# A group-normalise, shift and blur kernel on 8 cores: twelve single-tile stores in place of eight, and tile 1 normalised ahead of the squares of tile 4

## Chip, cores and metric

One Trainium2 chip, all 8 cores, each with its own share of the batch and channels. The metric is the device time in microseconds of the slowest core, as the median of several runs.

## Reference

```python
# x: 32 x 384 x 64 x 64 float32; 48 positions of 8 channels each
def _gn(v, G=32, eps=1e-5):            # over 12 channels x 64 x 64
    ...
    return ((g - m) / jnp.sqrt(s + eps)).reshape(v.shape)

def _L0_conv_ref(inp, offset):         # offset: 48 x 2, near multiples of 16
    off_round = jax.lax.stop_gradient(jnp.round(offset))
    out = _displace(inp, off_round.astype(jnp.int32))   # shift, zeros come in
    frac = offset - off_round
    ...
    kern = jnp.exp(-(dx * dx + dy * dy) / (2.0 * SIGMA ** 2))   # 3 x 3
    kern = kern / jnp.sum(kern, axis=(1, 2), keepdims=True)
    ...                                # depthwise 3 x 3 convolution
    return out

x = x + _L0_conv_ref(_gn(x), L0_conv_offset)
```

## The kernel before

Each core holds 12 tiles of 128 partitions x 4096 float32 (2,048 KB), a whole image in each partition; all of them stay in SBUF and are updated in place. SyncE issues the 12 loads on one DMA queue, then the stores on the same queue, in a fixed order; tile 11 takes the last slot, whose load waits until tile 1, which is normalised into that slot, has had its row taps. VectorE (four tiles) and ScalarE (eight tiles: a pass for the mean, a pass for the squares) make the statistics; TensorE sums them over the groups in six rounds. ScalarE then normalises a tile into `work`, and VectorE blurs it: two row taps and three column taps, the last of which adds into the tile (tiles 2 and 5 have their row taps on TensorE). A store waits for `blurred` of every tile of its group, and the groups of before are [0, 1], [4], [2], [3], [7, 8], [5], [9, 10] and [6, 11]. VectorE and ScalarE follow the fixed programs `run_on_plan`.

Of the kernel before, what the change touches and what calls it, by code (L numbers as in the profile page):

```python
# [23 lines left out]
B, C, H, W = 32, 384, 64, 64  # L24
HW = H * W
# [16 lines left out]
PIECE = 512  # L42
# [14 lines left out]

STORE_ORDER = [0, 1, 4, 2, 3, 7, 8, 5, 9, 10, 6, 11]

STORES = [[0, 1], [4], [2], [3], [7, 8], [5], [9, 10], [6, 11]]  # L60
assert [t for group in STORES for t in group] == STORE_ORDER

TENSOR_ROWS = [2, 5]
# [59 lines left out]
def norm_shift_blur(nc, x, plan_row, out):  # L123
# [40 lines left out]
    with ctx:  # L164
# [88 lines left out]
        def pieces_of(t):  # L253
            return tiles[:, slot(t), :].rearrange("p (n e) -> p n e", e=PIECE)
# [37 lines left out]

        def parts(t):

            return 2 if t in TENSOR_ROWS else 1

        def normed_parts(t):

# [10 lines left out]
        def wait_rows(engine, t, third=-1):  # L309

            if t in TENSOR_ROWS:
                engine.wait_ge(tensor_rows, THIRDS * TENSOR_ROWS.index(t) + third % THIRDS + 1)
            else:
                engine.wait_ge(rows_done, VECTOR_ROWS.index(t) + 1)
# [120 lines left out]
        def _(act):  # L435
# [20 lines left out]
            def square_pass(t):  # L456
                n = SCALAR_STATS.index(t)

                act.wait_ge(means_done, n + 1)
                nc.scalar.activation(unread[:], tiles[:, slot(t), :], ACT.Square, bias=nmean_i[:, t:t + 1],  # L460
                                     accum_out=m2_i[:, t:t + 1], saturate=False).then_inc(squares_done, 1)

            def root(t):

                act.wait_ge(var_summed, rank(t) + 1)
                nc.scalar.activation(std[:, t:t + 1], var_ps[:, 0:1], ACT.Sqrt,  # L466
                                     bias=tapsum2_eps[:, t:t + 1], scale=tapsum2[:, t:t + 1]).then_inc(std_done, 1)
# [34 lines left out]
            def run_on_plan():  # L502
                exps()
                mean_pass(0)
                square_pass(0)
                act.wait_ge(ready, TAPS_READY)
                root(0)
                normalise(0)
                mean_pass(3)
                square_pass(3)  # L510
                mean_pass(4)
                root(1)
                square_pass(4)
                normalise(1)
                mean_pass(6)
                root(2)
                square_pass(6)
                normalise(2, 0)
                normalise(2, 1)
                root(4)  # L520
                normalise(4)
                mean_pass(7)
                square_pass(7)
                normalise(2, 2)
                mean_pass(8)
                square_pass(8)
                root(5)
                mean_pass(10)
                normalise(5, 0)
                normalise(5, 1)  # L530
                root(3)
                normalise(3)
                root(7)
                square_pass(10)
                normalise(7)
                root(8)
                normalise(8)
                normalise(5, 2)
                mean_pass(11)
                square_pass(11)  # L540
                for t in LAST_TILES:
                    root(t)
                    normalise(t)
# [29 lines left out]
        def _(dve):  # L573
# [63 lines left out]
                                                  batch_of[rows, source, :].unsqueeze(2).broadcast_to(  # L637
                                                      [HALF, BATCHES, to_end - to_first])).then_inc(masks_done, 1)

            def tile_stats(t, halves=(0, 1)):  # L640

                n = VECTOR_STATS.index(t)
                count = HW // PIECE
                for half in halves:
                    if half == 0:
                        dve.wait_ge(loaded[t], 16)
                        if n:

                            dve.wait_ge(pieces_done, n * (count + 1))
                    for i in range(half * count // 2, (half + 1) * count // 2):  # L650
                        nc.vector.bn_stats(pieces[:, i, :], pieces_of(t)[:, i, :]).then_inc(pieces_done, 1)  # L651
                if halves[-1] == 1:

                    dve.wait_ge(pieces_done, n * (count + 1) + count)
                    if n:

                        dve.wait_ge(vector_stats, 2 * n)
                    nc.vector.bn_aggr(mean_var[:], pieces[:].rearrange("p n s -> p (n s)")).then_inc(pieces_done, 1)  # L658

                    dve.wait_ge(pieces_done, (n + 1) * (count + 1))  # L660
                    nc.vector.tensor_scalar(nmean_i[:, t:t + 1], mean_var[:, 0:1], -1.0, None,
                                            ALU.mult).then_inc(vector_stats, 1)
                    nc.vector.tensor_scalar(m2_i[:, t:t + 1], mean_var[:, 1:2], float(HW), None,  # L663
                                            ALU.mult).then_inc(vector_stats, 1)
# [52 lines left out]
            taps_taken = [0]  # L717
            taken = {}

            STEPS = {1: [(0, 0), (1, 0), (2, 0)], 2: [(0, 0), (1, 0), (0, 1), (1, 1), (2, 0), (2, 1)]}  # L720

            def row_tap(t, nth):
                n, cols = VECTOR_ROWS.index(t), W - SHIFT[t][1]
# [21 lines left out]

            def column_tap(t, step, source, rows, reach):

                nth, part = STEPS[parts(t)][step]
                tap = (0, -1, 1)[nth]
                first, end = part * (H - rows) // parts(t), (part + 1) * (H - rows) // parts(t)  # L750
                if part == parts(t) - 1:
                    end = H
                lo, hi = max(0, -tap, first), min(end, H - rows - tap)
                y = image(t)[:, lo:hi, 0:reach]
                b = source[:, lo + tap:hi + tap, 0:reach]
                if nth == 0:
                    ins = nc.vector.tensor_tensor(y, b, y, ALU.add)  # L757
                else:

                    dve.wait_ge(col_taps, taken[nth - 1, part])  # L760
                    ins = nc.vector.scalar_tensor_tensor(y, b, ratio[:, (tap + 1) // 2, 2 * t + 1:2 * t + 2], y,  # L761
                                                         ALU.mult, ALU.add)
                if nth < 2:
                    ins.then_inc(col_taps, 1)
                    taps_taken[0] += 1
                    taken[nth, part] = taps_taken[0]
                else:
                    ins.then_inc(blurred[t], 1)

            def blur(t, between=None):  # L770

                between = between or {}
                row_steps = 2 if t in VECTOR_ROWS else 0
                for k in range(row_steps + 3 * parts(t)):
                    if k < row_steps:
                        row_tap(t, k)
                    else:  # L780
                        nth, part = STEPS[parts(t)][k - row_steps]
                        if nth == 0:

                            wait_rows(dve, t, part + 1)
                        column_tap(t, k - row_steps, rowblur(t), SHIFT[t][0], seen(t))
                    for do, what in between.get(k, ()):
                        do(what)

            def run_on_plan():
                zero_edge(0)  # L790
                zero_edge(1)
                zero_edge(2)
                make_diagonals(2)
                tile_stats(1)
                spread(0)
                tile_stats(2, [0])
                finish(0)
                tile_stats(2, [1])
                blur(0, {2: [(zero_edge, 4)]})
                spread(1)  # L800
                tile_stats(5, [0])
                finish(1)
                tile_stats(5, [1])
                blur(1, {0: [(spread, 2)], 1: [(free_last_slot, 1)], 2: [(finish, 2)], 3: [(spread, 3)]})
                finish(4)
                blur(4)
                tile_stats(9)
                blur(2, {2: [(finish, 5), (zero_edge, 5), (zero_edge, 3), (zero_edge, 7), (make_diagonals, 5)],
                         3: [(spread, 4)], 4: [(finish, 3)]})
                blur(3, {0: [(finish, 7)], 1: [(zero_edge, 8)]})  # L810
                blur(7, {0: [(finish, 8)]})
                blur(8)
                blur(5, {2: [(zero_edge, 9), (zero_edge, 10), (zero_edge, 6), (zero_edge, 11)], 4: [(spread, 5)]})
                finish(9)
                blur(9, {4: [(finish, 10)]})
                blur(10, {2: [(finish, 6)]})
                blur(6, {0: [(finish, 11)]})
                blur(11)
# [28 lines left out]
            def blur_general(t):  # L847
# [35 lines left out]
                step(nc.vector.scalar_tensor_tensor(b, wide(t, 0)[:, :, 1:1 + W], ratio[:, 1, 2 * t:2 * t + 1], b,  # L883
                                                    ALU.mult, ALU.add))
                assert done[0] == base + GENERAL_STEPS
                for k in range(3 * parts(t)):
                    column_tap(t, k, b, 0, W)

            def run_off_plan():
# [119 lines left out]
```

## Time and profile before

| | before |
|---|---|
| median of 3 runs | 152.93 us (152.65 to 153.09) |
| profiled execution: time | 153.13 us |
| profiled execution: span of the slowest core (core 5) | 151.3 us |
| spans of the 8 cores | 148.8 to 151.3 us |
| busy, core 5: VectorE / ScalarE / TensorE | 114.3 / 87.5 / 51.8 us |
| the data queue, core 5 | 2880 packets, 50.37 MB, 95.9% of 16 engines' span |
| HBM read / written, core 5 | 25.21 / 25.17 MB |
| last VectorE instruction (tile 11), core 5 | begins at 136.10 us, 1.28 us in the chain |
| stores of two tiles | 4, of 4096 KB, 14.6 us median from issue to landing |
| stores of one tile | 4, of 2048 KB, 12.1 us median from issue to landing |

The span runs from a core's first to its last instruction; the time of a run also holds what lies around it. A DMA share is the mean share of a stretch in which the core's 16 DMA engines worked on packets; a packet is booked with its end, so that a short stretch can show more than 1. "L757" is line 757 of the kernel.

### The profile page before, as it was taken

To read this page: it belongs to the slowest core of one execution; us is meant where nothing else is said; L and a number is where in the kernel's file an instruction comes from. 1 tells how busy PE (TensorE), PEld (TensorE's weight loads), DVE (VectorE), ACT (ScalarE), POOL (GpSimd) and SP (SyncE) were. 2 spreads that over 40 slices of the span, in tenths; PEclk is the share of its full clock that TensorE was granted. 3 is DMA by queue.
4 is the path that set the end of the run, shared out by engine and by line. 5 is a ranking of instruction groups with operands and counts; after the bars stand their busy time and mean duration, and the time that the engine had idled before them with its cause. 6 is when DMAs were issued, how large, how long until landed. Compare 5 with 4: busy or idle time off the path is not lost.

```text
span 151.3 us, 960 instructions; the slowest of 8 cores (148.8 to 151.3 us)
## 1 busy us (share of the span) xinstructions
PE 51.8 (34%) x274; PEld 33.5 (22%) x274; DVE 114.3 (75%) x194; ACT 87.5 (58%) x76; POOL 0.2 (0%) x4
## 2 busy tenths in 40 slices
PE   0000003200420424399999146999423320000000
PEld 0000003200420424334445144555223320000000
DVE  5004895899979699869999999999998689993000
ACT  0303970499979989499997979679802345000000
POOL 0000000000000000000000000000000000000000
PEclk9999999999999999999999955699965555555555
DMA  3999999999999999999999999999699899989893
GB/s 102 340 262 312 310 346 342 338 346 346 329 342 338 355 342 346 333 336 307 355 398 420 364 329 346 355 355 351 247 407 394 286 351 353 407 294 398 303 390 156
DMA packets 2889, 50.45 MB, mean 333 GB/s; under 512 B 321, under 2 KB 322, under 8 KB 322
## 3 DMA queue, kind: packets, MB, share of 16 engines
q1 hardware_dynamic: 2880, 50.37, 95.9%
q14 instruction: 5, 0.04, 0.1%
q8 instruction: 2, 0.03, 0.1%
q10 hardware_dynamic: 2, 0.00, 0.0%
HBM read 25.21 MB, written 25.17 MB: 333 GB/s over the span
## 4 chain that ended last, share of the span: by engine, by line
DVE 48%; DMA 26%; issue 8%; PE 3%; ACT 3%; SPq 2%; DVEq 0%
DMA tiles<-x 26%; DVE tiles L761 18%; DVE tiles L757 9%; DVE pieces L651 6%; DVE work L736 6%; DVE work L742 5%; PE nmean_ps L362 2%; ACT work L490 2%; SPq L328 2%; PE var_ps L355 1%; ACT shift L473 1%; DVE scale L690 1%; DVE mean_var L658 1%; DVE apart L681 0%; DVE apart L678 0%
## 5 line engine op out<-in xcount | busy, mean ns | idle before, releaser
L460 ACT ACTIVATE unread<-tiles,nmean_i 128x4096 fp8e4<-128x4096 f32 x8 | 29.6, 3704 | 0.2
L453 ACT ACTIVATE unread<-tiles 128x4096 fp8e4<-128x4096 f32 x8 | 28.8, 3603 | 0.1
L761 DVE SCALAR_TENSOR_TENSOR tiles<-work,ratio,tiles 128x1568 f32<-128x1568 f32 (+11 forms) x18 | 20.5, 1136 | 0.6
L651 DVE BATCH_NORM_STATS2 pieces<-tiles 128x6 f32<-128x512 f32 x32 | 19.5, 677 | 0.8 <-DMA tiles<-x 0.8
L761 DVE SCALAR_TENSOR_TENSOR tiles<-rowblur_ps,ratio,tiles 128x1472 f32<-128x1472 f32 (+7 forms) x10 | 17.4, 1750 | 0.1
L490 ACT ACTIVATE work<-tiles,shift,scale 128x1024 f32<-128x1024 f32 (+4 forms) x15 | 16.6, 1124 | 0.4
L362 PE MATMUL nmean_ps<-nmean_i,mask 128*64 128x1 f32 x100 | 8.2, 224 | 23.2 <-issue 17.9
L736 DVE SCALAR_TENSOR_TENSOR work<-work,ratio 128x1568 f32<-128x1568 f32 (+5 forms) x9 | 10.4, 1159 | 4.7 <-ACT work L490 4.3
L399 PE MATMUL rowblur_ps<-work,diagonal 128*128 128x512 f32 (+1 forms) x24 | 13.3, 637 | 1.5 <-DVE tiles L761 1.5
L362 PEld LDWEIGHTS nmean_ps<-nmean_i,mask 128*64 128x64 f32 x100 | 7.7, 182 | 24.1 <-issue 18.6
L403 PE MATMUL rowblur_ps<-work,diagonal 128*128 128x512 f32 (+1 forms) x24 | 12.5, 607 | 0.0
L401 PE MATMUL rowblur_ps<-work,diagonal 128*128 128x504 f32 (+1 forms) x24 | 12.4, 600 | 0.0
L355 PE MATMUL var_ps<-var_i,mask 128*128 128x1 f32 x16 | 4.6, 357 | 18.2 <-DVE var_i L683 14.4
L466 ACT ACTIVATE std<-var_ps,tapsum_eps,tapsum 128x1 f32<-128x1 f32 x12 | 4.1, 345 | 11.1 <-PE var_ps L362 11.0
L742 DVE SCALAR_TENSOR_TENSOR work<-work,ratio 128x1504 f32<-128x1504 f32 (+5 forms) x9 | 10.0, 1115 | 0.2
L757 DVE TENSOR_TENSOR tiles<-work,tiles 128x1568 f32<-128x1568 f32 (+5 forms) x9 | 9.9, 1096 | 0.3
L355 PE MATMUL nmean_ps<-nmean_i,mask 128*128 128x1 f32 x6 | 1.4, 294 | 25.0 <-DVE m_i L663 25.0
L473 ACT ACTIVATE shift<-nmean_g,scale 128x1 f32<-128x1 f32 x12 | 3.5, 290 | 9.8 <-DVE scale L690 9.8
L757 DVE TENSOR_TENSOR tiles<-rowblur_ps,tiles 128x1536 f32<-128x1536 f32 (+2 forms) x5 | 8.5, 1707 | 0.1
L355 PEld LDWEIGHTS var_ps<-var_i,mask 128*128 128x128 f32 x16 | 4.0, 310 | 18.8 <-DVE var_i L683 14.9
L362 PE MATMUL var_ps<-var_i,mask 128*64 128x1 f32 x80 | 6.4, 244 | 3.0 <-ACT std L466 2.0
L603 DVE TENSOR_TENSOR frac<-tiles 128x24 f32<-128x24 f32 x1 | 0.2, 184 | 9.0 <-issue 9.0
(50 smaller groups left out, 52.1 us busy)
## 6 DMA issues: line engine op xcount, KB each, us to landing
tiles<-x SPq DMA_DIRECT2D x11, 2048.0 KB, 40.0
out<-tiles SPq DMA_DIRECT2D x4, 4096.0 KB, 14.6
out<-tiles SPq DMA_DIRECT2D x4, 2048.0 KB, 12.1
tiles<-x SPq DMA_DIRECT2D x1, 2088.0 KB, 10.6
work<-plan_row ACTq DMA_DIRECT2D x1, 0.6 KB
```

The lines of the kernel that those rows point to most:

```text
L362: last = nc.tensor.matmul(to[HALF * h:HALF * (h + 1)], mask[:, MASKS.index(groups), sh, :], src[:, st:st + 1], start=(n == 0 and not toget ...
L399: nc.tensor.matmul(to[:, :, 0:seen(t)], diagonal[:, 0], by_rows(flat, 1, t)[:, y, 0:seen(t)], start=True, stop=False)
L401: nc.tensor.matmul(to[:, :, 0:cols - 1], diagonal[:, 2], by_rows(flat, 1, t)[:, y, 1:cols], start=False, stop=False)
L403: last = nc.tensor.matmul(to[:, :, 0:seen(t)], diagonal[:, 1], by_rows(flat, 0, t)[:, y, 0:seen(t)], start=False, stop=True)
L453: nc.scalar.activation(unread[:], tiles[:, slot(t), :], ACT.Identity, scale=-1.0 / HW, accum_out=nmean_i[:, t:t + 1], saturate=False).then ...
L460: nc.scalar.activation(unread[:], tiles[:, slot(t), :], ACT.Square, bias=nmean_i[:, t:t + 1], accum_out=m2_i[:, t:t + 1], saturate=False). ...
L490: nc.scalar.activation(by_rows(normed_flat(t), 1, t)[:, at:at + height, 0:W - cols], image(t)[:, first:first + height, cols:W], ACT.Identi ...
L651: nc.vector.bn_stats(pieces[:, i, :], pieces_of(t)[:, i, :]).then_inc(pieces_done, 1)
L736: nc.vector.scalar_tensor_tensor(to, left, ratio[:, 0, 2 * t:2 * t + 1], at, ALU.mult, ALU.add).then_inc(near_tap, 1)
L742: nc.vector.scalar_tensor_tensor(b, by_rows(flat, 1, t)[:, :, 1:cols], ratio[:, 1, 2 * t:2 * t + 1], b, ALU.mult, ALU.add).then_inc(rows_d ...
L757: ins = nc.vector.tensor_tensor(y, b, y, ALU.add)
L761: ins = nc.vector.scalar_tensor_tensor(y, b, ratio[:, (tap + 1) // 2, 2 * t + 1:2 * t + 2], y, ALU.mult, ALU.add)
```

## The change

Every tile gets a store of its own, issued in the same order, when its own blur is done; the order of the tiles in `out` stays. ScalarE normalises tile 1 before it makes the squares of tile 4, and not after. On VectorE the last column tap of tile 1 is made in two halves (one instruction more), the statistics of tile 5 are cut after three of their eight pieces and not after four, and the small steps of rounds 2 and 3 of the statistics move by one tap.

```diff
-STORES = [[0, 1], [4], [2], [3], [7, 8], [5], [9, 10], [6, 11]]
+STORES = [[t] for t in STORE_ORDER]
...
         def parts(t):
 
-            return 2 if t in TENSOR_ROWS else 1
+            return 2 if t in TENSOR_ROWS or t == 1 else 1
...
                 mean_pass(4)
                 root(1)
+                normalise(1)
                 square_pass(4)
-                normalise(1)
                 mean_pass(6)
...
-            def tile_stats(t, halves=(0, 1)):
+            def tile_stats(t, first=0, end=HW // PIECE):
...
-            STEPS = {1: [(0, 0), (1, 0), (2, 0)], 2: [(0, 0), (1, 0), (0, 1), (1, 1), (2, 0), (2, 1)]}
+            WHOLE = None
+
+            def steps_of(t):
+
+                if t == 1:
+                    return [(0, WHOLE), (1, WHOLE), (2, 0), (2, 1)]
+                if parts(t) == 1:
+                    return [(0, WHOLE), (1, WHOLE), (2, WHOLE)]
+                return [(0, 0), (1, 0), (0, 1), (1, 1), (2, 0), (2, 1)]
...
             def column_tap(t, step, source, rows, reach):
 
-                nth, part = STEPS[parts(t)][step]
+                nth, part = steps_of(t)[step]
                 tap = (0, -1, 1)[nth]
-                first, end = part * (H - rows) // parts(t), (part + 1) * (H - rows) // parts(t)
-                if part == parts(t) - 1:
-                    end = H
+                first, end = 0, H
+                if part == 0:
+                    end = (H - rows) // 2
+                if part == 1:
+                    first = (H - rows) // 2
...
-                tile_stats(2, [0])
+                tile_stats(2, 0, 4)
                 finish(0)
-                tile_stats(2, [1])
+                tile_stats(2, 4)
                 blur(0, {2: [(zero_edge, 4)]})
                 spread(1)
-                tile_stats(5, [0])
+                tile_stats(5, 0, 3)
                 finish(1)
-                tile_stats(5, [1])
-                blur(1, {0: [(spread, 2)], 1: [(free_last_slot, 1)], 2: [(finish, 2)], 3: [(spread, 3)]})
+                tile_stats(5, 3)
+                blur(1, {1: [(free_last_slot, 1), (spread, 2)], 2: [(finish, 2)], 4: [(spread, 3)]})
                 finish(4)
```

## Rows read from the trace of the kernel before

**Rows 1.** Core 5: busy time by stretch; the last columns are clock, DMA share, GB/s.
```profile
20.00:40.00 20.00, 2.58 (x20) 2.41 (x21) 17.64 (x32) 12.91 (x11) 0.00 (x0) 1.00 1.00 342
...
80.00:105.00 25.00, 18.19 (x101) 11.40 (x100) 24.31 (x36) 20.45 (x21) 0.00 (x0) 0.80 1.00 358
105.00:109.00 4.00, 1.94 (x6) 0.77 (x5) 3.89 (x5) 3.97 (x4) 0.00 (x0) 1.00 0.77 303
109.00:125.00 16.00, 5.32 (x52) 4.88 (x52) 13.37 (x26) 4.04 (x10) 0.00 (x0) 0.55 0.97 343
125.00:145.00 20.00, 0.00 (x0) 0.00 (x0) 11.93 (x12) 2.08 (x4) 0.00 (x0) 0.50 0.99 356
```

**Rows 2.** Core 5, VectorE in order of time: tiles 1, 7 and 8.
```profile
50.70 2.36 DVE L736 SCALAR_TENSOR_TENSOR rowblur_ps<-tiles,ratio 128x2048 f32<-128x2048 f32 x1 [1.21 <-ACT tiles L490]
...
100.82 1.54 DVE L761 SCALAR_TENSOR_TENSOR tiles<-work,ratio,tiles 128x528 f32<-128x528 f32 x2
...
105.59 2.06 DVE L761 SCALAR_TENSOR_TENSOR tiles<-work,ratio,tiles 128x784 f32<-128x784 f32 x2
```

More of the change, by code:

```diff
@@ L638, in prologue @@
                                                       [HALF, BATCHES, to_end - to_first])).then_inc(masks_done, 1)
-            def tile_stats(t, halves=(0, 1)):
+            def tile_stats(t, first=0, end=HW // PIECE):
                 n = VECTOR_STATS.index(t)
                 count = HW // PIECE
[L644 to L652, printed above, removed]
+                if first == 0:
+                    dve.wait_ge(loaded[t], 16)
+                    if n:
+                        dve.wait_ge(pieces_done, n * (count + 1))
+                for i in range(first, end):
+                    nc.vector.bn_stats(pieces[:, i, :], pieces_of(t)[:, i, :]).then_inc(pieces_done, 1)
+                if end == count:
                     dve.wait_ge(pieces_done, n * (count + 1) + count)
@@ L765, in column_tap @@
                     taps_taken[0] += 1
-                    taken[nth, part] = taps_taken[0]
+                    for p in (0, 1, WHOLE) if part is WHOLE else (part,):
+                        taken[nth, p] = taps_taken[0]
                 else:
@@ L776, in blur @@
                 row_steps = 2 if t in VECTOR_ROWS else 0
-                for k in range(row_steps + 3 * parts(t)):
+                for k in range(row_steps + len(steps_of(t))):
                     if k < row_steps:
@@ L780, in blur @@
                     else:
-                        nth, part = STEPS[parts(t)][k - row_steps]
+                        nth, part = steps_of(t)[k - row_steps]
                         if nth == 0:
-                            wait_rows(dve, t, part + 1)
+                            wait_rows(dve, t, (part or 0) + 1)
                         column_tap(t, k - row_steps, rowblur(t), SHIFT[t][0], seen(t))
@@ L885, in blur_general @@
                 assert done[0] == base + GENERAL_STEPS
-                for k in range(3 * parts(t)):
+                for k in range(len(steps_of(t))):
                     column_tap(t, k, b, 0, W)
```

## The prediction

> The data queue bounds this kernel. It is busy without a gap through the loads (share 1.00) and through the first stores, and falls short in one place: 105 to 109 us, with a share of 0.77, and a little behind it, 0.97 and 0.99 [rows 1]. The store of tiles 7 and 8 waits for tile 8, whose last tap ends at 107.65 us, although tile 7 was done at 102.36 us [rows 2]; the queue has by then run dry. With a store of its own, tile 7 is in the queue some 5 us earlier, and the dry stretch goes. It is worth 0.23 x 4 = 0.9 us, and the shares behind it 0.03 x 16 + 0.01 x 20 = 0.7 us, together at most 1.6 us of the slowest core [rows 1]. A tile takes about 5.9 us at 356 GB/s, and with one more tile in hand no later blur should leave the queue dry.
>
> The order on ScalarE removes at most the 1.21 us that VectorE waits ahead of tile 1 [rows 2], and may give as much back at tile 4. Neither is on the path: the loads keep the queue full until about 79 us, and the first store only joins it behind them. I put this at 0.
>
> Filling the gaps will not return all of it, as cores that run now while others stand dry may share a limit; I take 1.3 of the 1.6 us: 152.9 - 1.3 = 151.6 us.
>
> The strongest way to the other side: rows of 16 KB move more slowly than the 32 KB rows of the paired stores. Loads of one tile ran at 342 GB/s, the late stores, mostly pairs, at 356 [rows 1]; eight tiles of 2.1 MB at the lower rate cost 49.1 - 47.1 = 2.0 us more, and the time would be 152.9 - 1.3 + 2.0 = 153.6 us. The stretch from 80 to 105 us, more than half of it single stores, shows 358 GB/s, which speaks against it.
>
> I predict 151.6 us, between 150.5 and 152.9; faster 0.70, the same 0.20, slower 0.10.

## The result and the profile after

The changed kernel is slower, by half a per cent.

| | before | changed |
|---|---|---|
| median | 152.72 us (152.43 to 153.62, 13 runs) | 153.57 us (153.10 to 154.39, 13 runs) |
| ratio to before | | 1.0050 (95%: 1.0035 to 1.0064) |
| profiled execution: time / span | 153.13 / 151.3 us (core 5) | 153.57 / 151.8 us (core 4) |
| the data queue: packets | 2880 | 3456 |
| the 16 DMA engines finish the last store, first to last | 0.3 to 2.0 us apart | 2.0 to 3.4 us apart |

The last row is worked out from the DMA records of the trace: each store ends with one small completion write on each of its 16 engines, and their times tell when each engine was done. The Trainium skill, "DMA: Bandwidth & Descriptors", in the section on why a DMA increments its semaphore by 16, says that a DMA runs on up to 16 engines that finish independently, and that only the full count means that all has landed; the 16 writes per store here agree.

The busy shares of core 4 of the changed kernel, for the stretches of [rows 1] (the last columns are clock, DMA share, GB/s):

```profile
20.00:40.00 20.00, 2.73 (x21) 2.56 (x22) 17.63 (x31) 12.90 (x11) 0.00 (x0) 1.00 1.00 341
80.00:105.00 25.00, 16.77 (x96) 10.72 (x95) 24.31 (x36) 20.46 (x21) 0.00 (x0) 0.73 1.01 357
105.00:109.00 4.00, 2.14 (x7) 0.94 (x5) 3.89 (x5) 3.97 (x4) 0.00 (x0) 1.00 1.00 352
109.00:125.00 16.00, 5.28 (x52) 4.85 (x52) 13.37 (x26) 4.03 (x10) 0.00 (x0) 0.56 1.02 353
125.00:145.00 20.00, 0.00 (x0) 0.00 (x0) 11.90 (x12) 2.04 (x4) 0.00 (x0) 0.50 1.01 353
```

The dry stretch of [rows 1] at 105 us is gone, as are the smaller ones: the share is 1.00 or more in every stretch. From 105 us on the rate of this core is 352 or 353 GB/s in each of them. In the kernel before, two other cores were above that rate in the stretch in which core 5 had run dry (0.77, [rows 1]): core 0, whose own pause lies at the start of the stretch, and core 4, which had not run dry. Cores 0 and 4 of the kernel before, 105 to 109 us:

```profile
105.00:109.00 4.00, 2.14 (x26) 1.46 (x24) 3.96 (x4) 1.85 (x2) 0.00 (x0) 1.00 1.02 426
105.00:109.00 4.00, 1.58 (x24) 1.46 (x24) 3.96 (x4) 1.63 (x2) 0.00 (x0) 0.95 1.00 397
```

The difference shows at the end. First core 5 of the kernel before, then core 4 of the changed one, the slowest of each:

```profile
147.00:148.00 1.00, 0.00 (x0) 0.00 (x0) 0.00 (x0) 0.00 (x0) 0.00 (x0) 0.50 0.67 262
148.00:149.00 1.00, 0.00 (x0) 0.00 (x0) 0.00 (x0) 0.00 (x0) 0.00 (x0) 0.50 1.06 459
149.00:150.00 1.00, 0.00 (x0) 0.00 (x0) 0.00 (x0) 0.00 (x0) 0.00 (x0) 0.50 0.16 66
```

```profile
147.00:148.00 1.00, 0.00 (x0) 0.00 (x0) 0.00 (x0) 0.00 (x0) 0.00 (x0) 0.50 1.14 426
148.00:149.00 1.00, 0.00 (x0) 0.00 (x0) 0.00 (x0) 0.00 (x0) 0.00 (x0) 0.50 0.55 229
149.00:150.00 1.00, 0.00 (x0) 0.00 (x0) 0.00 (x0) 0.00 (x0) 0.00 (x0) 0.50 0.35 147
150.00:151.00 1.00, 0.00 (x0) 0.00 (x0) 0.00 (x0) 0.00 (x0) 0.00 (x0) 0.50 0.04 16
```

Before, the queue is still in full work between 148 and 149 us (1.06) and then stops. Changed, the share decays over three microseconds (0.55, 0.35, 0.04): some engines are done, and the last one sets the end.

VectorE's last column taps of tiles 7, 8 and 11 in the changed kernel, in order of time, stand where they stood ([rows 2] for 7 and 8; tile 11 ended at 137.38 us before):

```profile
100.77 1.54 DVE L770 SCALAR_TENSOR_TENSOR tiles<-work,ratio,tiles 128x528 f32<-128x528 f32 x2
...
105.53 2.06 DVE L770 SCALAR_TENSOR_TENSOR tiles<-work,ratio,tiles 128x784 f32<-128x784 f32 x2
...
134.71 2.64 DVE L770 SCALAR_TENSOR_TENSOR tiles<-work,ratio,tiles 128x1056 f32<-128x1056 f32 x2
```

So nothing in the arithmetic moved the end. Where the reordering did act, its gain was gone by tile 4. The same view, tile 1's first row tap, the first copy of round 3 and tile 4's first row tap:

```profile
48.68 2.35 DVE L743 SCALAR_TENSOR_TENSOR rowblur_ps<-tiles,ratio 128x2048 f32<-128x2048 f32 x1
...
61.36 0.16 DVE L675 COPY nmean_g<-nmean_ps 128x3 f32<-128x3 f32 x1 [0.99 <-PE nmean_ps L362]
...
65.71 1.85 DVE L743 SCALAR_TENSOR_TENSOR work<-work,ratio 128x1568 f32<-128x1568 f32 x1 [2.06 <-ACT work L490]
```

Tile 1 begins its taps at 48.68 us and not at 50.70 us [rows 2], without a wait; then 0.99 us are lost to a sum of round 3, and tile 4 begins at 65.71 us (65.75 us before).

### The profile page after: what moved, and what is told of

It is laid out like the page before. It is cut to its first block, busy times and chain, and to the rows that moved or that the text cites. A ratio compares the mean times of both kernels' runs of the same rounds, so it can differ in the third digit from the quotient of the medians.

```text
span 151.7 us, 963 instructions; the slowest of 8 cores (150.3 to 151.8 us)
## 1 busy us (share of the span) xinstructions
PE 51.5 (34%) x274; PEld 33.8 (22%) x274; DVE 114.7 (76%) x195; ACT 87.7 (58%) x76; POOL 0.2 (0%) x4
## 3 DMA queue, kind: packets, MB, share of 16 engines
q1 hardware_dynamic: 3456, 50.37, 96.8%
## 4 chain that ended last, share of the span: by engine, by line
DVE 49%; DMA 26%; issue 7%; ACT 3%; PE 3%; SPq 2%; DVEq 0%
DMA tiles<-x 26%; DVE tiles L770 16%; DVE tiles L766 9%; DVE pieces L650 6%; DVE work L743 6%; DVE work L749 5%; ACT work L490 2%; SPq L328 2%; DVE rowblur_ps L749 2%; DVE rowblur_ps L743 2%; PE nmean_ps L362 1%; PE var_ps L362 1%; PE var_ps L355 1%; DVE scale L689 1%; ACT shift L473 1%
## 5 line engine op out<-in xcount | busy, mean ns | idle before, releaser
L770 DVE SCALAR_TENSOR_TENSOR tiles<-rowblur_ps,ratio,tiles 128x1472 f32<-128x1472 f32 (+8 forms) x11 | 17.6, 1611 | 0.1
L399 PE MATMUL rowblur_ps<-work,diagonal 128*128 128x512 f32 (+1 forms) x24 | 12.9, 624 | 0.4 <-DVE tiles L770 0.4
L403 PE MATMUL rowblur_ps<-work,diagonal 128*128 128x512 f32 (+1 forms) x24 | 11.9, 578 | 0.0
```

Source lines behind the costliest of these rows:

```text
L399: nc.tensor.matmul(to[:, :, 0:seen(t)], diagonal[:, 0], by_rows(flat, 1, t)[:, y, 0:seen(t)], start=True, stop=False)
```

## The experiments

Four theories were tested. Theory A (skew, the distance in time between the first and the last engine to finish the same store): as long as the queue is never empty, each of the 16 DMA engines works through its own share at its own pace and they finish apart; a dry stretch lines them up again, as the fast ones wait for the next store while the slow ones catch up. With single stores there is none, so the last store ends late. Its rivals: B, rows of 16 KB are slower than rows of 32 KB (a store of two tiles writes 32 KB for each partition, a store of one tile 16 KB); C, the order on ScalarE costs; D, more stores cost more.

The first four kernels ran on a chip on which the kernel before takes 155.74 us (154.68 to 157.38, 35 runs), the last four on one on which it takes 153.09 us (152.56 to 155.09, 31 runs). The finish of the last store (first, mean and last of the 16 engines, in us from the first load's packet, averaged over the 8 cores of the one profiled execution) is worked out from the DMA records as above:

| kernel | median us | ratio to before (95%) | first | mean | last |
|---|---|---|---|---|---|
| before (first profile) | 152.72 | 1 | 146.48 | 146.74 | 147.16 |
| changed (first profile) | 153.57 | 1.0050 (1.0035 to 1.0064) | 145.21 | 146.64 | 148.14 |
| slower chip: before + single stores | 155.96 | 1.0003 (0.9972 to 1.0035) | 147.38 | 148.84 | 150.29 |
| slower chip: changed, pairs put back | 155.47 | 0.9990 (0.9964 to 1.0016) | 147.99 | 148.54 | 149.45 |
| slower chip: singles with the pairs' waits | 155.69 | 1.0001 (0.9963 to 1.0038) | 148.01 | 148.57 | 149.69 |
| slower chip: only [7, 8] split | 155.31 | 0.9957 (0.9926 to 0.9988) | 148.22 | 148.66 | 149.71 |
| faster chip: changed | 153.67 | 1.0053 (1.0026 to 1.0080) | 145.18 | 146.67 | 148.25 |
| faster chip: singles, two late waits | 153.00 | 1.0004 (0.9981 to 1.0027) | 146.76 | 147.06 | 147.60 |
| faster chip: singles with the pairs' waits | 153.29 | 1.0010 (0.9995 to 1.0024) | 146.93 | 147.20 | 147.64 |
| faster chip: changed, pairs put back | 152.86 | 0.9992 (0.9979 to 1.0005) | 146.59 | 146.81 | 147.13 |

### Single stores alone, in the kernel before

```diff
-STORES = [[0, 1], [4], [2], [3], [7, 8], [5], [9, 10], [6, 11]]
+STORES = [[t] for t in STORE_ORDER]
```

> The kernel before with twelve single stores and nothing else changed. Theory A (skew): the queue never runs dry after the loads, so the 16 DMA engines are never lined up again and the slowest of them sets the end. This kernel is as slow as the changed one, ratio about 1.005 to the kernel before, the share of every stretch from 82 us on is 1.00, and the 16 engines finish the last store some 3 us apart (before: 0.3 to 2.0 us, changed: 2.0 to 3.4 us). Theory B (rows): 16 KB rows cost more than 32 KB rows, also 1.005. Theory C (ScalarE order): the reordering is what costs, and this kernel takes the time of before or less, ratio 0.992 to 1.000.

Measured: 155.96 us, ratio 1.0003. No dry stretch, and the engines finished 2.1 to 4.1 us apart, as A said, but the time did not rise clear of noise, so its ratio is missed. It is 0.49 us above the pairs put back on the same chip (next run), with intervals that overlap; this run neither shows nor excludes C. What differs on this chip is that the queue is behind: 80 us after the first packet a core has moved about 26.2 MB, and about 26.9 MB in the first profiles. With the pairs put back a core's engines stood idle for 0.8 us in the three places where a pair can keep the queue waiting, and for 2.5 us on the faster chip (means over the 16 engines and the 8 cores, worked out from the DMA records): a paired store is more often ready before the queue asks for it, and the pairs lose and gain less.

### The pairs put back, in the changed kernel (slower chip)

> The changed kernel with the eight stores of before; the order on ScalarE and VectorE stays as changed. A and B: the time of before, ratio 1.000, with dry stretches near 105, 122 and 134 us and a finish 0.3 to 2 us apart. C: ratio 1.005.

Measured: 155.47 us, ratio 0.9990, engines 0.9 to 2.3 us apart. C's 1.005 lies outside the interval (0.9964 to 1.0016), which is as wide as the effect looked for; and the single stores alone had not shown that effect on this chip either.

### Single stores with the waits of the pairs (slower chip)

```diff
+WAIT_ALSO = {0: 1, 7: 8, 9: 10, 6: 11}
...
                 for t in group:
                     wait_blurred(sp, t)
+                    if t in WAIT_ALSO:
+                        wait_blurred(sp, WAIT_ALSO[t])
```

> The changed kernel with twelve single stores, but the store of tile 7 waits also for tile 8, that of 9 also for 10, that of 6 also for 11 and that of 0 also for 1, as the pairs do. Rows are of 16 KB, the waits are those of before. Theory A: the queue runs dry as before, engines line up in the dry stretches, and the time falls back to that of before, ratio 1.000 (0.998 to 1.002), finish of the last store under 2 us apart. Theory B: the rows are still short, ratio 1.005 or more.

Measured: 155.69 us, ratio 1.0001, engines 1.1 to 2.3 us apart. In A's range, with an interval (0.9963 to 1.0038) that ends short of B's 1.005; but as the single stores without the waits took 155.96 us here, 0.27 us more and within the noise, the time decides little. The spread of the engines did what A says with rows of 16 KB.

### Only the pair [7, 8] split (slower chip)

```diff
-STORES = [[t] for t in STORE_ORDER]
+STORES = [[0, 1], [4], [2], [3], [7], [8], [5], [9, 10], [6, 11]]
```

> The changed kernel with the pairs [0, 1], [9, 10] and [6, 11] put back as one store each, and only [7, 8] split. The dry stretch near 105 us goes, and with it most of the later ones, as the queue is then a tile ahead of the blurs; 768 rows of 16 KB are 384 rows of 32 KB again. Theory A: no dry stretch, engines stay 2 to 3 us apart, the time is near that of the changed kernel, ratio 1.003 to 1.005. Theory B: three of four pairs have their long rows, at most a quarter of the loss is left and a dry stretch is saved, ratio 0.997 to 1.001.

Measured: 155.31 us, ratio 0.9957. A's number is missed. Its premise was too: the queue still waited for the pairs [9, 10] and [6, 11], with the engines of a core idle for 0.2 to 1.2 us some 125 us after the first packet and for 0.2 to 0.7 us some 12 us later (means over the 16 engines), and they finished 0.5 to 2.1 us apart. The interval reaches into B's range. It is the best time of the four: the early dry stretch is gone, the late ones are there. The run suggests that the late ones do no harm, but does not tell A from B.

### The changed kernel itself, on the faster chip

> The changed kernel itself, beside the three others on one chip. Theory A (skew): slower than each of the three others by 0.3 to 0.6%, and its 16 engines finish the last store 2 to 4 us apart, the last of them 1.2 to 2 us behind their mean.

Measured: 153.67 us, ratio 1.0053; the engines finished 2.1 to 4.0 us apart, the last one 148.25 - 146.67 = 1.6 us behind the mean. The slowdown of the first result is there again.

### Single stores, with the last two waits of the pairs alone

```diff
+WAIT_ALSO = {9: 10, 6: 11}
```

> Twelve single stores; tile 9's waits also for tile 10 and tile 6's also for tile 11, those of tiles 7 and 0 wait for nothing more. Theory A: short dry stretches near 124 and 137 us line the engines up late, which is when it counts, so the last store's engines finish 1 to 2 us apart and the kernel is 0.3 to 0.5% faster than the changed one. Theory B (short rows) and theory D (the number of stores): the same time as the changed kernel.

Measured: 153.00 us, ratio 1.0004; 0.67 us (0.4%) faster than the changed kernel, with the same twelve stores, the same rows and the same arithmetic, and later permission to store. B and D had no difference here. The slowest core (0) in the windows around the two waits:

```profile
121.00:124.00 3.00, 0.86 (x6) 0.79 (x6) 1.85 (x3) 1.25 (x3) 0.00 (x0) 0.50 0.95 322
124.00:127.00 3.00, 0.00 (x0) 0.00 (x0) 2.86 (x6) 1.56 (x3) 0.00 (x0) 0.50 0.78 303
134.00:137.00 3.00, 0.00 (x0) 0.00 (x0) 2.93 (x3) 0.00 (x0) 0.00 (x0) 0.50 1.00 360
137.00:140.00 3.00, 0.00 (x0) 0.00 (x0) 0.90 (x1) 0.00 (x0) 0.00 (x0) 0.50 0.73 295
148.00:149.00 1.00, 0.00 (x0) 0.00 (x0) 0.00 (x0) 0.00 (x0) 0.00 (x0) 0.50 1.07 410
149.00:150.00 1.00, 0.00 (x0) 0.00 (x0) 0.00 (x0) 0.00 (x0) 0.00 (x0) 0.50 0.77 328
150.00:151.00 1.00, 0.00 (x0) 0.00 (x0) 0.00 (x0) 0.00 (x0) 0.00 (x0) 0.50 0.05 16
```

And the slowest core (4) of the changed kernel on the same chip:

```profile
124.00:127.00 3.00, 0.00 (x0) 0.00 (x0) 2.86 (x5) 1.85 (x4) 0.00 (x0) 0.50 1.02 358
...
137.00:140.00 3.00, 0.00 (x0) 0.00 (x0) 0.00 (x0) 0.00 (x0) 0.00 (x0) 0.50 0.98 344
148.00:149.00 1.00, 0.00 (x0) 0.00 (x0) 0.00 (x0) 0.00 (x0) 0.00 (x0) 0.50 0.46 197
149.00:150.00 1.00, 0.00 (x0) 0.00 (x0) 0.00 (x0) 0.00 (x0) 0.00 (x0) 0.50 0.15 66
150.00:151.00 1.00, 0.00 (x0) 0.00 (x0) 0.00 (x0) 0.00 (x0) 0.00 (x0) 0.50 0.04 16
```

The dry stretches (0.78 and 0.73) are back, and the end is a cliff (1.07, 0.77, 0.05) where the changed kernel has a slope (0.46, 0.15, 0.04). This core is the slowest of a profiled execution that took 153.55 us, above that kernel's median; the averages of the table are the fairer comparison: mean finish 0.39 us later, last finish 0.65 us earlier.

### Single stores with all the waits of the pairs (faster chip)

> Twelve single stores with all the waits of the pairs. A: 0.3 to 0.5% faster than the changed kernel, equal to the pairs within 0.15%. B and D: the same as the changed kernel and 0.3 to 0.6% slower than the pairs.

Measured: 153.29 us, ratio 1.0010: 0.38 us (0.25%) under the changed kernel, a little less than A said, and 0.43 us (0.28%) over the pairs, more than the 0.15% of A, though the intervals overlap. Its slowest run (153.43 us) was below all but one of the changed kernel's (153.26 us and more). In the last microseconds of the slowest core (6) the engines end together:

```profile
148.00:149.00 1.00, 0.00 (x0) 0.00 (x0) 0.00 (x0) 0.00 (x0) 0.00 (x0) 0.50 1.13 442
149.00:150.00 1.00, 0.00 (x0) 0.00 (x0) 0.00 (x0) 0.00 (x0) 0.00 (x0) 0.50 0.08 33
```

### The pairs put back, in the changed kernel (faster chip)

> The changed kernel with the eight stores of before. A, B and D: 0.3 to 0.6% faster than the changed kernel. Theory C (the order on ScalarE costs): the same as the changed kernel.

Measured: 152.86 us, ratio 0.9992; 0.81 us (0.5%) under the changed kernel. The two differ in the stores alone, so C falls. The slowest core (1):

```profile
148.00:149.00 1.00, 0.00 (x0) 0.00 (x0) 0.00 (x0) 0.00 (x0) 0.00 (x0) 0.50 1.21 492
149.00:150.00 1.00, 0.00 (x0) 0.00 (x0) 0.00 (x0) 0.00 (x0) 0.00 (x0) 0.50 0.01 0
```

## Why the prediction was wrong

**The main cause.** The change kept the DMA queue full to the end, and so removed the stretches in which its 16 engines were lined up. They finished the last store 2.0 to 3.4 us apart and not 0.3 to 2.0 us; their mean finish hardly moved (146.74 us before, 146.64 us changed), and the last of them came 1.0 us later (147.16 and 148.14 us, averages over the cores of one execution each). With the twelve single stores kept, and only the stores of tiles 9 and 6 held back until tiles 10 and 11 were done as well, the kernel took 153.00 us where the changed one took 153.67 us on the same chip, ratios to the kernel before of 1.0004 (0.9981 to 1.0027) and 1.0053 (1.0026 to 1.0080). Later permission to store made it faster, and rows, number of stores and arithmetic were the same; the last engine finished 0.65 us earlier (147.60 and 148.25 us) although the mean finish came 0.39 us later (147.06 and 146.67 us). With the single stores of tiles 0 and 7 held back for tiles 1 and 8 too, so that all the waits of the four paired stores were there, it took 153.29 us, and with the eight stores of before 152.86 us.

**Right: what bounds the kernel.** The forecast said that the DMA queue sets the time and that VectorE and ScalarE do not. The last blur step on VectorE, which is a tap of tile 11, ended at 137.35 us in the changed kernel, 137.38 us before, with the kernel's end some 14 us behind.

**Right: what the split does to the queue.** Giving each tile a store of its own was to remove the dry stretch at 105 us and those behind it. From 105 to 109 us the queue of the slowest core has a share of 1.00 in the changed kernel, against 0.77 before.

**Wrong: that a dry microsecond is a lost one.** This is the step that failed. The forecast took the share that the queue of one core was missing as time won back, 0.9 + 0.7 us, and kept 1.3 us of it. In the kernel before, a core lost 2.3 us of its engines' time to pauses, averaged over the 8 cores, and got some 2 us of it back by running above 352 GB/s (both worked out from the DMA records, from 82 us after the first packet to 4 us before the last; 18.6 and 16.5 us over the 8 cores, the second an estimate, as the rate also swings about its mean in the changed kernel, which has no pauses). The rows show it as well: in the four microseconds in which core 5 had a share of 0.77, core 4, which was not dry, moved 397 GB/s, and core 0, with its own pause at their start, 426 GB/s. In the changed kernel every core stays at 344 to 354 GB/s from 109 to 145 us. The idle time of one core was bandwidth for others, and for the same core a little later. So the whole prize was about 0.3 us by this estimate and not 1.3 us; the mean finish of the engines came 0.1 us earlier. The Trainium skill, "HBM Reference", in its specifications for trn2, says that the two cores of a domain share its bandwidth, some 358 GB/s each with both streaming and about 425 GB/s for a core streaming alone; the levels of 352 and 426 GB/s here agree. By that rule a core's pause is its neighbour's gain; which core gained from which pause no run here separates, as most cores paused within 2 us of one another (104 to 106 us after the first packet), and at the turn from loads to stores, near 80 us, all cores ran at 426 to 434 GB/s in their best microsecond with none of them paused. The forecast took a fifth off because the cores may share a limit; it should have taken off nearly all.

**Wrong by omission: a mean share says nothing of the slowest engine.** The stretches of a mean share of 1.00 hide that 16 engines work through 16 lists. In the kernel before, core 0's engines completed a store 4.2 us apart before the first pause, 2.2 us after it, 1.0 us after the second and 0.3 us at the end, after the third. The pauses cost the mean little and gave the slowest engine time to catch up. Core 4, the only one whose engines never stood idle together, kept the widest distance, 2.0 us. In the changed kernel the distance was 1.9 to 3.2 us at the first store, so it had grown in the loads; behind that it grew by 1.0 us at most, and no pause took it away. None of this was in the sum, and it turned a gain of a few tenths into a loss of 0.85 us.

**The named rival had the time and not the reason.** It said that rows of 16 KB move more slowly than rows of 32 KB, and came to 153.6 us; 153.57 us was measured, by luck. Its price was the difference between loads (342 GB/s) and late stores (356 GB/s), not between short and long rows. Steady stores ran at the same rate in both kernels: 16 KB took 739 to 749 ns of an engine in the second half of the first paired store before, and 732 to 750 ns in the single store at the same place of the changed kernel (means of each of the 8 cores). Of the 0.81 us between the changed kernel and the same with the four paired stores put back (153.67 and 152.86 us on one chip), single stores with the waits of the pairs took back 0.38 us (153.29 us), and with two of these waits 0.67 us (153.00 us). What is left between single stores with all the pairs' waits and the pairs themselves, 153.29 and 152.86 us, ratios 1.0010 (0.9995 to 1.0024) and 0.9992 (0.9979 to 1.0005), may be a cost of shorter rows or of four more stores, up to some 0.4 us; the intervals overlap, and it stays open.

**Right: the order on ScalarE is worth nothing.** The changed kernel with the eight stores of before took 152.86 us, ratio 0.9992 (0.9979 to 1.0005). Tile 1's taps began 2.0 us earlier (48.68 and 50.70 us), more than the 1.21 us that the forecast took for the most, and tile 4's at the same time (65.71 and 65.75 us).

**What the size of the effect hangs on.** On a chip whose loads were slower (26.2 MB a core in the first 80 us and not 26.9; the kernel before at 155.74 us) single stores in the kernel before gave a ratio of 1.0003 (0.9972 to 1.0035). The engines ended as far apart as elsewhere, 2.1 to 4.1 us. But the queue was late there, and with the changed kernel's pairs put back its pauses were shorter, 0.8 us for a core and 2.5 us on the faster chip, and lined the engines up less: the last one finished 0.9 us behind the mean and not 0.3 us (149.45 and 148.54 us; 147.13 and 146.81 us). So there was less for single stores to lose. That this is the whole reason is argued and not shown. The best time on that chip, ratio 0.9957 (0.9926 to 0.9988), had only the pair of tiles 7 and 8 split, which leaves the late pauses in place. That fits with early pauses being a small loss and late ones worth having, but the intervals of that chip overlap, and it was not repeated on the other one.

## What to carry to other kernels

When a full DMA queue sets the end, look at how far apart its engines finish and not only at the mean share: the last tens of microseconds as windows of one microsecond show a cliff or a slope, and the slope is what a pause before the last transfers can take away. Before pricing a dry stretch as lost time, look at what the other cores did in it: where their rate rose above the level at which all stream, most of it was not lost. And splitting a transfer so that it can start sooner is worth its cost only if the earlier start brings the end of the last engine forward; here the queue did wait for the start, and the end came later all the same.

## What the runs showed of the hardware

- The 16 DMA engines of a core finish the same transfer apart under a never-empty queue: 1.1 to 3.0 us at the first load, 1.6 to 4.5 us at the last load and up to 5.7 us in the stores.
- Pauses of 0.8 us each (mean over the 16 engines), some 122 and 134 us after the first packet, cut the distance on core 0 of the kernel before from 1.9 to 1.0 and then to 0.3 us.
- After the turn from loads to stores, near 80 us, every core of every kernel ran above 390 GB/s for 4 to 6 us, with 426 to 434 GB/s in its best microsecond, though none had paused; why is open.
- Two chips differed by 2.65 us in the time of the same kernel (153.09 and 155.74 us), and on the slower one the cost of single stores was not clear of noise.
